# Graph layer on one core: row scales from PSUM, three forms split straight from the accumulators, first and last pair reordered

### What does this kernel compute?

```python
def layer(x, adj, weight, bias):            # x: 8192x256 f32, adj: 8192x8192 int32 of 0 and 1
    h = maximum(layernorm(x), 0.0)
    a = adj.astype(float32)
    deg = sum(a, axis=1, keepdims=True)
    x1 = a @ h / deg
    return x + concatenate([x1, h], axis=1) @ weight + bias
```

### Which lines change?

The row scales of a group keep the reciprocal `r0` and the product `mr0` of mean and reciprocal in PSUM (in the bank of `acc_c`), and the shift is made from `mr0` rather than from the finished scale. The scales of the first tile pair and the largest weight come before the statistics of the second. The forms are numbered anew, so that the three that are no sums (B11, B22, B21) stand together: ScalarE writes their high parts straight from PSUM, DVE makes their low parts straight from PSUM, a step earlier in its order than `low_forms` before, and PE waits for these low parts before it writes the PSUM buffer again. ScalarE's later operation takes the four other forms alone. The left sums of the first chunk move to step 31. In the last pair the products of the last two chunks are interleaved, M7 comes last, and DVE adds M7 from PSUM onto the scaled row; the last rows go out in two DMAs.

```diff
--- before.py
+++ after.py
@@ -42,13 +42,13 @@
     NORM_AT = {j0 - 3: g for g, (j0, j1) in enumerate(GROUPS) if j0 >= 4}
     STATS_AT = {0: (4, 5, 6, 7), 1: (8,), 2: (9,), 3: (10,), 4: (11,), **{j - STATS: (j,) for j in range(12, NQ)}}
     LOAD_AT = 26
-    FILL_AT = 26
+    FILL_AT = (26, 28)
 
     assert Q == 4 and F == 256 and FO == 256 and F * SCALE ** 2 < 65504 ** 2 and NB == 16 and NP == 32
 
     A21, A22, A11, A12, S1, S2, S4 = range(7)
     S3 = A21
-    B11, T1, B22, B21, T3, T2, T4 = range(7)
+    B11, B22, B21, T1, T3, T2, T4 = range(7)
     B12 = -1
     HP = 780
     M1, M2, M6, M5, M7, M3, M4 = range(7)
@@ -115,6 +115,7 @@
         p_t = [ps(f"p_t{i}", [P, 2, FC, P], fp32) for i in range(2)]
         p_max = ps("p_max", [P, 512], fp32)
         p_gz = [acc_a, acc_b]
+        r0, mr0 = [acc_c[:, 2 * NQ * n:2 * NQ * (n + 1)].rearrange("p (j u) -> p j u", j=NQ) for n in range(2)]
         acc = {M1: acc_a[:, 0, 0:256], M2: acc_a[:, 0, 256:512], M6: acc_a[:, 1, 0:256], M4: acc_a[:, 1, 256:512],
                M7: acc_b[:, 0, 0:256], M5: acc_b[:, 1, 0:257], M3: acc_c[:, 0:257]}
 
@@ -242,13 +243,10 @@
             with sp.Fori(1, NP) as p:
                 send(p - 1)
                 load_z(p)
-            sp.wait_ge(fin_done, 2 * NP - 1)
-            for g in range(Q):
-                sp.dma_start(row_v[NP - 1, g, :, FO:2 * FO], res[K * g:K * g + K, 1]).then_inc(sent, 16)
-            sp.wait_ge(fin_done, 2 * NP)
-            for g in (0, 1):
-                sp.dma_start(row_v[NP - 1, g, :, 0:FO], res[K * g:K * g + K, 0]).then_inc(sent, 16)
-            sp.wait_ge(sent, 16 * Q * (NP + 1))
+            for m in range(2):
+                sp.wait_ge(fin_done, 2 * NP - 1 + m)
+                sp.dma_start(row_v[NP - 1].rearrange("g k (m f) -> g k m f", m=2)[:, :, m], res[:, m]).then_inc(sent, 16)
+            sp.wait_ge(sent, 16 * Q * (NP - 1) + 32)
 
         @block.gpsimd
         def _(pool):
@@ -277,8 +275,8 @@
 
                 pool.wait_ge(g_out, j + 1)
                 g = gt[:, j % GB]
-                step(pool.tensor_tensor(g[:, T1 + 1:T3 + 2:T3 - T1], g[:, B11 + 1:B22 + 2:B22 - B11],
-                                        g[:, 0:1].broadcast_to([P, 2, H]), ALU.subtract))
+                step(pool.tensor_tensor(g[:, T1 + 1:T3 + 2], g[:, B11 + 1:B22 + 2], g[:, 0:1].broadcast_to([P, 2, H]),
+                                        ALU.subtract))
                 step(pool.tensor_tensor(g[:, T2 + 1], g[:, B22 + 1], g[:, T1 + 1], ALU.add))
                 pool.tensor_tensor(g[:, T4 + 1], g[:, B21 + 1], g[:, T2 + 1], ALU.subtract).then_inc(t_ready, 1)
 
@@ -368,23 +366,23 @@
             def take_g(j):
 
                 act.wait_ge(g_done, j + 1)
-                after(act, form_ready, j + 1 - GB)
+                nc.scalar.activation(forms[:, j, 0:DB, 0:H], p_gz[j % 2][:, 0, H:2 * FO].rearrange("p (s f) -> p s f", s=DB),
+                                     ACT.Copy, scale=DOWN / SCALE)
                 after(act, form_rest, j + 1 - GB)
-                nc.scalar.activation(gt[:, j % GB, 0:6].rearrange("p (u s) f -> p u (s f)", u=2)[:, :, 0:FO], 
-                                     p_gz[j % 2][:, 0].rearrange("p (u f) -> p u f", u=2), ACT.Copy,
+                nc.scalar.activation(gt[:, j % GB, 0:4].rearrange("p s f -> p (s f)"), p_gz[j % 2][:, 0], ACT.Copy,
                                      scale=DOWN / SCALE).then_inc(g_out, 1)
 
             def high_forms(j):
 
                 act.wait_ge(t_ready, j + 1)
-                nc.scalar.activation(forms[:, j, :, 0:H], gt[:, j % GB, 1:8], ACT.Copy).then_inc(form_high, 1)
+                nc.scalar.activation(forms[:, j, DB:7, 0:H], gt[:, j % GB, DB + 1:8], ACT.Copy).then_inc(form_high, 1)
 
             for g in (1, 3):
                 act.dma_start(xb[0][K * g:K * g + K, :, 0], tiles_of(x, 0, g)[:, :, 0:F]).then_inc(x_first, 16)
             act.dma_start(wsb[:, :, 1, :], weight.rearrange("(s c p) f -> s p c f", s=2, p=P)[1]).then_inc(w_in, 16)
             sqrt_var(0)
+            relu(0)
             sqrt_var(1)
-            relu(0)
             high_hT(0)
             relu(1)
             high_weight()
@@ -414,17 +412,14 @@
                 take(used_a, p * CHUNKS + CHUNKS, pc[:, M1:M2 + 1, 0:256], acc_a[:, 0].rearrange("p (s f) -> p s f", s=2))
                 take(acc_done, p * 3 + 1, pc[:, M5], acc[M5])
                 take(acc_done, p * 3 + 2, pc[:, M6:M4 + 1:M4 - M6, 0:256], acc_a[:, 1].rearrange("p (s f) -> p s f", s=2))
-                take(acc_done, p * 3 + 3, pc[:, M7, 0:256], acc[M7])
                 if not isinstance(p, int) or p < NP - 1:
-                    take(used_b, p * CHUNKS + CHUNKS, pc[:, M3], acc[M3])
+                    take(acc_done, p * 3 + 3, pc[:, M7, 0:256], acc[M7])
+                take(used_b, p * CHUNKS + CHUNKS, pc[:, M3], acc[M3])
 
             pair(0)
             with act.Fori(1, NP - 1) as p:
                 pair(p)
             pair(NP - 1)
-            act.wait_ge(fin_done, 2 * NP)
-            for g in (2, 3):
-                act.dma_start(row_v[NP - 1, g, :, 0:FO], res[K * g:K * g + K, 0]).then_inc(sent, 16)
 
         @block.vector
         def _(dve):
@@ -453,15 +448,17 @@
                 j = slice(*GROUPS[g])
                 mean, var = mv[:, j, :, 0], mv[:, j, :, 1]
                 dve.wait_ge(std_ready, g + 1)
-                step(nc.vector.reciprocal(rs[:, j], std[:, j]))
-                step(nc.vector.scalar_tensor_tensor(out=r1[:, j], in0=var, scalar=EPS, in1=rs[:, j],
+                step(nc.vector.reciprocal(r0[:, j], std[:, j]))
+                step(nc.vector.scalar_tensor_tensor(out=r1[:, j], in0=var, scalar=EPS, in1=r0[:, j],
                                                     op0=ALU.add, op1=ALU.mult))
-                step(nc.vector.scalar_tensor_tensor(out=r1[:, j], in0=r1[:, j], scalar=-0.5 * SCALE, in1=rs[:, j],
+                nc.vector.scalar_tensor_tensor(out=mr0[:, j], in0=mean, scalar=-1.0, in1=r0[:, j],
+                                               op0=ALU.mult, op1=ALU.mult)
+                step(nc.vector.scalar_tensor_tensor(out=r1[:, j], in0=r1[:, j], scalar=-0.5 * SCALE, in1=r0[:, j],
                                                     op0=ALU.mult, op1=ALU.mult))
-                step(nc.vector.scalar_tensor_tensor(out=rs[:, j], in0=r1[:, j], scalar=1.5 * SCALE, in1=rs[:, j],
-                                                    op0=ALU.add, op1=ALU.mult))
-                nc.vector.scalar_tensor_tensor(out=nb[:, j], in0=mean, scalar=-1.0, in1=rs[:, j],
-                                               op0=ALU.mult, op1=ALU.mult).then_inc(norm_ready, 1)
+                nc.vector.scalar_tensor_tensor(out=rs[:, j], in0=r1[:, j], scalar=1.5 * SCALE, in1=r0[:, j],
+                                               op0=ALU.add, op1=ALU.mult)
+                nc.vector.scalar_tensor_tensor(out=nb[:, j], in0=r1[:, j], scalar=1.5 * SCALE, in1=mr0[:, j],
+                                               op0=ALU.add, op1=ALU.mult).then_inc(norm_ready, 1)
 
             def low_hT(j):
                 dve.wait_ge(hT_high, j + 1)
@@ -476,9 +473,11 @@
                                                in1=z, op0=ALU.mult, op1=ALU.add).then_inc(z_done, 1)
 
             def low_forms(j):
-                dve.wait_ge(form_high, j + 1)
-                nc.vector.tensor_tensor(forms[:, j, 0:DB, H:2 * H], gt[:, j % GB, 1:DB + 1], forms[:, j, 0:DB, 0:H],
-                                        ALU.subtract).then_inc(form_ready, 1)
+                dve.wait_ge(g_out, j + 1)
+                nc.vector.scalar_tensor_tensor(out=forms[:, j, 0:DB, H:2 * H],
+                                               in0=p_gz[j % 2][:, 0, H:2 * FO].rearrange("p (s f) -> p s f", s=DB),
+                                               scalar=DOWN / SCALE, in1=forms[:, j, 0:DB, 0:H],
+                                               op0=ALU.mult, op1=ALU.subtract).then_inc(form_ready, 1)
 
             def largest_weight():
                 dve.wait_ge(w_in, 48)
@@ -568,9 +567,9 @@
 
             dve.wait_ge(consts, 1)
             norm_stats(0)
-            norm_stats(1)
             norm_scale(0)
             largest_weight()
+            norm_stats(1)
             norm_scale(1)
             scale_factors()
             low_hT(0)
@@ -588,17 +587,18 @@
                     low_hT(s + TRANS)
                 for j in STATS_AT.get(s, ()):
                     norm_stats(j)
-                if FILL_AT <= s < FILL_AT + 2:
-                    blocks(0, 0, 0, s - FILL_AT)
-                if FILL_AT + 2 <= s < FILL_AT + 5:
-                    left_sum(0, 0, s - FILL_AT - 2)
+                if s in FILL_AT:
+                    blocks(0, 0, 0, FILL_AT.index(s))
                 if s == NQ:
                     blocks(0, 1, 0, 0)
                     blocks(0, 1, 0, 1)
                 if s > NQ:
                     left_sum(0, 1, s - NQ - 1)
-                if 0 <= s + REST < NQ:
```

(87 more changed lines are left out.)

### What does the profiler show before the change?

How to read it: one execution, slowest core, us unless ns; L and a number is a source line. 1 busy time by engine, 2 the same in 40 slices (tenths; PEclk the granted TensorE clock), 3 DMA queues, 4 the chain that set the end, 5 groups by cost and what they waited for, 6 DMA issues and landing times.

```text
span 917.9 us, 20996 instructions
## 1 busy us (share of the span) xinstructions
PE 888.5 (97%) x8066; PEld 788.4 (86%) x8066; DVE 824.3 (90%) x1063; ACT 172.1 (19%) x331; POOL 483.2 (53%) x613
## 2 busy tenths in 40 slices
PE   4999989999999999999999999999999999999997
PEld 3888878888888888888888888888888888888886
DVE  6999999988888888998898889889988888889995
ACT  4988831111110000111111111111000011111110
POOL 1889894345555555545555444455545545554430
PEclk9999999999999999999999999999999999999999
DMA  8755469999999999999999999999999999999931
GB/s 227 198 155 140 96 145 215 220 221 214 204 190 187 199 188 200 202 198 201 184 199 192 191 191 192 192 183 199 193 192 190 191 196 197 198 190 195 187 66 34
DMA packets 93654, 168.75 MB, mean 184 GB/s; under 512 B 10432, under 2 KB 12096, under 8 KB 93632
## 3 DMA queue, kind: packets, MB, share of 16 engines
q0 software_dynamic: 69632, 134.23, 80.5%
q1 hardware_dynamic: 23472, 33.78, 12.7%
q10 hardware_dynamic: 528, 0.46, 0.2%
HBM read 285.87 MB, written 16.78 MB: 330 GB/s over the span
## 4 chain that ended last, share of the span: by engine, by line
PE 82%; DVE 11%; POOL 3%; DMA 2%; issue 1%; ACT 0%; SPq 0%; POOLq 0%
PE acc_a L701 46%; PE acc_b L701 23%; PE acc_c L701 12%; DVE stats L446 2%; DVE ring L468 2%; DVE stage L475 2%; DVE forms L480 1%; DMA stage<-in_adj_dram 1%; POOL forms L273 1%; DVE mv L449 1%; POOL work L280 1%; DVE work L459 1%; POOL work L282 1%; DVE work L457 1%; POOL work L283 0%
## 5 line engine op out<-in xcount | busy, mean ns | idle before, releaser
L701 PE MATMUL acc_a<-forms,ring 128*128 128x256 f16 x4096 | 488.6, 272 | 1.1 <-ACT work L373 0.6
L701 PEld LDWEIGHTS acc_a<-forms,ring 128*128 128x128 f16 x4096 | 399.3, 98 | 50.3 <-DVE ring L518 1.0
L286 POOL DMA_DIRECT2D stage<-in_adj_dram x256 | 148.6, 583 | 252.0 <-DVE ring L522 217.7
L701 PE MATMUL acc_b<-forms,ring 128*128 128x257 f16 (+1 forms) x2048 | 266.5, 273 | 0.3 <-DVE ring L530 0.3
L701 PEld LDWEIGHTS acc_b<-forms,ring 128*128 128x128 f16 x2048 | 199.7, 98 | 25.3 <-DVE ring L530 1.0
L522 DVE STREAM_TRANSPOSE ring<-stage 128x1024 uint32<-128x1024 uint32 x128 | 155.3, 1213 | 27.6 <-PE acc_c L701 27.6
L534 DVE TENSOR_TENSOR ring<-ring 128x2048 f16<-128x2048 f16 x128 | 160.7, 1256 | 4.3
L410 ACT ACTIVATE work<-acc_a 128x512 f32<-128x512 f32 x64 | 38.3, 598 | 670.9 <-PE acc_a L701 670.9
L518 DVE STREAM_TRANSPOSE ring<-stage 128x1024 uint32<-128x1024 uint32 x128 | 158.4, 1237 | 1.9 <-DMA stage<-in_adj_dram 1.8
L701 PE MATMUL acc_c<-forms,ring 128*128 128x257 f16 x1024 | 133.8, 273 | 0.0
L538 DVE TENSOR_TENSOR ring<-ring 128x1024 f16<-128x1024 f16 x128 | 115.7, 904 | 4.3
(11 more groups left out here) (68 smaller groups left out, 535.5 us busy)
## 6 DMA issues: line engine op xcount, KB each, us to landing
stage<-in_adj_dram POOLq DMA_DIRECT2D x256, 512.0 KB, 9.0
out_dram<-stage SPq DMA_DIRECT2D x64, 128.0 KB, 2.2
work<-out_dram SPq DMA_DIRECT2D x128, 64.0 KB, 2.5
out_dram<-work SPq DMA_DIRECT2D x124, 64.0 KB, 1.7
stage<-in_x_dram SPq DMA_DIRECT2D x60, 128.0 KB, 2.8
stage<-in_x_dram SPq DMA_DIRECT2D x6, 64.0 KB, 2.8
ring<-in_L_gnn_weight_dram SPq DMA_DIRECT2D x2, 128.0 KB, 3.5
ring<-in_L_gnn_weight_dram ACTq DMA_DIRECT2D x1, 256.0 KB, 3.5
```

Of the source, the lines that this page charges most:

```text
L286: pool.dma_start(stage[K * q:K * q + K, slot], adj_v[p, y, q]).then_inc(staged[slot], 16)
L701: last = nc.tensor.matmul(acc[to], ring_e[:, b, left, w, :, e], forms[:, 2 * (8 * y + w0 + w) + e, right, 0:width], start=(fresh and c == ...
```

### What were the times without the change?

| | |
|---|---|
| time, median of 3 runs | 919.55 us (918.8 to 919.58) |
| the profiled execution: time, span | 919.62 us, 917.9 us |
| busy: PE, DVE, POOL, ACT | 97%, 90%, 53%, 19% |
| chain that ended last, by engine | PE 82%, DVE 11%, POOL 3%, DMA 2% |
| left sums in DVE, mean of each (L530, L534, L538) | 751, 1256, 904 ns |
| first product of the 32 pairs begins at | 125.18 us |
| transposes of a chunk in DVE, mean of each (L518, L522) | 1237, 1213 ns |

### Did it help?

The edit hardly moved the run time (-0.17%).

| | before | after |
|---|---|---|
| time, median of 17 runs | 919.55 us | 917.79 us |
| lowest to highest | 918.51 to 920.09 | 916.13 to 919.82 |
| span of the profiled execution | 917.9 us | 916.3 us |

The ratio of after to before is 0.9983, with a 95% interval of 0.9975 to 0.9990. By the ratio the change saves about 1.6 us, where 6.9 were forecast.

The account below looks back on a forecast made before the run. The long loop of products, bound by PE, was taken as unchanged; the stretches around it were to save 2.2 + 3.5 + 2 - 3 + 2.2 = 6.9 us, giving 912.7 us, range 909.3 to 916.5.

Parts of the forecast that it names:

- Start: First tile pair: scaling and largest-weight search fit into the wait ending at 7.07 us; 2.2 us less on the chain.
- Preparation: 20 to 104 us: DVE operations shorten with one operand in PSUM, PE idle returns, 3.5 us; 104 to 125 us, further 2.
- Hand-over: Products begin at 125.18 us: three left sums and two transposes now precede the last low part; 3 us taken back.
- Long loop: The long loop of products after the hand-over: bound by PE and unchanged by the change.
- End: After the last product: only two PSUM operations, about 0.5 us each, follow; 2.2 us less.
- The strongest way to the other side: Low part each step and hand-over DVE queue cost PE 6 us more than gained: 921.5 us; slower given 0.04.

### Why was the prediction wrong?

The kernel went from 919.55 to 917.79 us, 0.17% faster (interval of the ratio 0.9975 to 0.9990). The forecast was 912.7 us, with 909.3 to 916.5 as its range. The direction held. The main cause of the small gain is the hand-over from the preparation to the products: TensorE came there 7.0 us earlier and lost 6.9 us of it on the spot, where 3 were forecast. With the last low part put ahead of most of the other VectorE work there, and nothing else altered, the kernel took 912.95 us (ratio to before 0.9939, 0.9923 to 0.9956). In the two profiles the account is: 7.0 us gained up to the first products, 6.9 lost at the hand-over, 1.7 gained in the long loop, 1.8 gained and 2.0 lost at the end, which leaves 1.6.

- **Start, forecast 2.2 us less:** 1.1 us at first, and nothing of it reached the products. The scales of the first pair and the search for the largest weight were to fit into the wait for the second half of the tile, which was over at 7.07 us. They take 3.65 us from the landing of the first half. It came at 4.81 us in this profile, so they ran to 8.46, and the scales of the second pair began at 9.85 instead of 10.30. In five other profiles with the new order the first half landed between 3.70 and 4.08 us, and the work ended at 7.35 us at the earliest, past 7.07 as well. The first z begins at 21.02 instead of 22.14, but the third at 27.5 against 27.4: TensorE had then waited 2.42 us for a low part, 1.4 us more than at the same place before.
- **Preparation, forecast 3.5 and 2 us less:** right in mechanism, and the gain a little larger. The operations that had read two SBUF operands beside GpSimd lost their stretching (678 to 156 ns for a scale operation, 663 to 526 ns for the low part); single low parts had taken 523 to 1476 ns and now took 516 to 559. TensorE's busy time between 25 and 104 us rose by 3.7 us, and the first products began 7.0 us earlier. The Trainium skill, "SBUF — State Buffer", section "Who interferes with whom", says that a DVE instruction with two SBUF inputs contends with a GpSimd instruction that reads SBUF, and one with a single SBUF input outside the two-port modes does not. The trace agrees, by the same four numbers; no run changed the operands alone. The 3.3 us behind 104 us, for which 2 had been put without a working, are in part work put off: three left sums, which took 2.06, 2.60 and 2.06 us there in the kernel before, had been moved to the hand-over.
- **Hand-over, forecast 3 us back:** this is the step that failed. The wait was 4.14 us, mis-sized by 1.1: the third left sum took 1.49 us beside GpSimd's work, where 0.90 is its mean, and z, 0.66 us, stood in the queue too. What the sum left out altogether is what the wait did to the clock. The products behind it ran at a granted clock of 0.50 until 129.4 us and took 7.10 us. With matmuls of no use filling the wait, the same products took 4.40 us at 1.00, though VectorE and GpSimd were as busy, and the kernel took 915.95 us. So the wait cost 4.1 and the clock 2.7 us, 6.8 for 3 forecast.
- **Long loop, forecast unchanged:** it gave 1.7 us, and the forecast had no part in that. The kernel before lost time in the second pair of row blocks, with waits of TensorE of 0.47 and 0.31 us for its blocks. The kernel after came to the loop at the same time (131.30 against 131.38), with VectorE further ahead, and had no such wait. With the hand-over mended TensorE came 7.1 us earlier, and waits of 0.65 and 0.31 us were back, so this gain hangs on TensorE's late arrival. As the gain in front and the loss at the hand-over cancel, and those at the end nearly do, it is about the whole measured gain, and that is luck.
- **End, forecast 2.2 us less:** VectorE's work behind the last product shrank by 1.8 us, about as forecast (3.33 to 1.51 us). But the prediction ended with VectorE and took the stores as unchanged. The two DMAs of 128 KB need 4.8 us to the end of the span where the small ones needed 2.8, and so the gain is gone. With the small ones put back alone the kernel took 916.29 us, and needed 3.4 us there. It is not the one queue: with the second large DMA on a queue of its own it stayed at 4.8 us and the DMA share at a quarter. The destination of the large DMA is written with the four row groups outermost. The Trainium skill, "DMA: Bandwidth & Descriptors", section "Why a DMA increments its semaphore by 16 and not by 1", says that a DMA is spread over the largest number of engines, up to 16, that divides the slowest dimension of both its access patterns. By that rule it would be four here. The share of 0.24 to 0.29 while they moved agrees with it, and 32-partition pieces reached 0.51. A single large DMA with another order of dimensions was not tried.
- **The strongest way to the other side** was that TensorE, held by the low part at every step and by the queue of VectorE work at the hand-over, would lose 6 us more than it gains in front. It named the right place with too small a weight. The low part did not hold TensorE at every step: it lost 3.8 us to it between 20 and 104 us, 2.42 of them in one wait. The 921.5 us given for this way do not follow from its words: 919.55 and 6, less the 2.2 of the end, are 923.4.

With hand-over and stores mended together the kernel took 910.97 us (ratio 0.9922, 0.9905 to 0.9940). That is near the forecast, though not by its terms: the start gave nothing, and the part before the hand-over gave more than was put down for it.

### What carries over to other kernels?

When a stage is made faster, look at what the next stage waits for first and what stands ahead of it in the queue of the engine that makes it: here nearly seven microseconds were lost, and putting four operations behind one short one gave 4.8 of the kernel's time back. Price a wait of TensorE between dense stretches with the slow matmuls that may follow it, not with its length alone. Add up the stages from the profiles: only then does it show that the measured gain came from a stage that was to stay as it was. Count the end of a kernel up to the last byte stored, and look at the DMA share there when the shape of a store is changed.

### What did the runs show of the hardware?

A standstill of TensorE of 4.14 us (up to 124.20) was followed by some 5 us at a granted clock of 0.50, and so it was in the two other profiles with the same hand-over, those with the last stores altered alone (4.14 and 4.16 us). Waits of 0.48 us at the same place and of 1.71 us in the preparation of the kernel before were not followed by a lower clock. A wait of 2.42 to 2.44 us near the start, in all six profiles with the new preparation, was followed by one in three of them (0.66 to 0.77 between 23 and 29 us) and not in the three others: the length of a wait alone did not tell. Two DMAs of 128 KB with the four row groups outermost moved 57 to 97 GB/s at a quarter of the DMA engines' time, from one queue or from two.
